# A Swin block on one core: first-norm statistics one unit further ahead and in pairs, the first fetch of a batch issued in the MLP, and ScalarE's rounding of returned rows placed between the two gelu groups

### What is the reference?

```python
def _ln(x, g, b):
    m = jnp.mean(x, axis=-1, keepdims=True)
    v = jnp.mean(jnp.square(x - m), axis=-1, keepdims=True)
    return (x - m) * jax.lax.rsqrt(v + EPS) * g + b
# x: (4, 256, 256, 96) f32; 3 heads of 32, windows of 8 x 8, shifted by 4
xs = jnp.roll(x, shift=(-SHIFT, -SHIFT), axis=(1, 2))
win = xs.reshape(B, H // WIN, WIN, W // WIN, WIN, C).transpose(0, 1, 3, 2, 4, 5).reshape(-1, WIN * WIN, C)
h = _ln(win, ln1_g, ln1_b)
q, k, v = (jnp.einsum('ntc,chd->nthd', h, w) + b for w, b in ((wq, bq), (wk, bk), (wv, bv)))
attn = jax.nn.softmax(jnp.einsum('nqhd,nkhd->nhqk', q, k) * (1.0 / np.sqrt(KD)), axis=-1)
o = jnp.einsum('nhqk,nkhd->nqhd', attn, v)
win = win + jnp.einsum('nqhd,hdc->nqc', o, wo) + bo
h2 = _ln(win, ln2_g, ln2_b)
win = win + jax.nn.gelu(h2 @ w1 + b1, approximate=False) @ w2 + b2
# windows back to (B, H, W, C), rolled by (SHIFT, SHIFT)
```

### Which lines change?

On VectorE, the attention stage takes the next batch's statistics of four units instead of three, and an MLP step j those of unit j + 4 instead of j + 3. On GpSimd, the finishes of the first norm all take pairs of units; in the MLP they stand in the even steps, the second norm's (now pairs as well, four instead of two of four units) in the odd steps 1 to 7, and both at the head of the step, ahead of the b2 add and the lower half. On ScalarE, the copy of the returned rows stands between the two gelu groups of a step, and `normalise1` undivided behind the second. On SyncE, the first fetch of the next attention stage is issued in step 13 of the MLP, and the wait for a batch's stores stands at the place of that fetch in the next stage, ahead of the first load.

```diff
--- before.py
+++ after.py
@@ -56,7 +56,7 @@
 GELU_AHEAD = FCHUNKS + 1
 LN_GROUP = 4
 LN_OPS = 9
-LN_CALLS = 15
+LN_CALLS = 16
 BLOCK = 32
 CBLOCKS = C // BLOCK
 TBLOCKS = P // BLOCK
@@ -330,9 +330,11 @@
                 for i in range(BATCH - 4, BATCH):
                     if i < BATCH - 1:
                         send_h1(batch + BATCH + i + 1, turned1_late)
+                    if i == BATCH - 3:
+                        for ready in h2T_ready:
+                            wait_apart(sp, ready, batch + BATCH - 1)
+                        fetch_h1(batch + BATCH + AHEAD, 1)
                     store(batch_row + i // 2, i % 2)
-
-                wait_apart(sp, stored, 16 * sum(LOAD_DMAS) * (batch_row + BATCH_ROWS))
 
             for n in range(6):
                 load_unit(n)
@@ -359,7 +361,10 @@
                 for s in range(BATCH):
                     if s in (10, 12, 14):
                         send_h1(batch + BATCH + (s - 10) // 2, turned1_early)
-                    fetch_h1(batch + s + 3, (s + 3) % 2)
+                    if s > 0:
+                        fetch_h1(batch + s + 3, (s + 3) % 2)
+                    else:
+                        wait_apart(sp, stored, 16 * sum(LOAD_DMAS) * batch_row)
                     row = batch_row + BATCH_ROWS + s // 2
                     load(row, row & (WROWS - 1), s % 2)
                     if s in (6, 9, 11):
@@ -369,6 +374,7 @@
                         n = (7, 10).index(s)
                         fetch_turned(batch + n, raw_early[n], n)
                 mlp_traffic(batch_row)
+            wait_apart(sp, stored, 16 * sum(LOAD_DMAS) * BATCHES * BATCH_ROWS)
 
         @block.gpsimd
         def _(pool):
@@ -482,7 +488,7 @@
                                         ALU.add).then_inc(b2_added, 1)
 
             FIRST_CALLS = 15
-            BATCH_0_CALLS = FIRST_CALLS + 9
+            BATCH_0_CALLS = FIRST_CALLS + 10
 
             def first_attention():
 
@@ -497,8 +503,8 @@
                         finish1(next(calls), s + 6, s + 6, 2)
                     if s == 10:
                         finish1(next(calls), BATCH, 0, 2)
-                    if s == 11:
-                        finish1(next(calls), BATCH + 2, 2, 1)
+                    if s == 12:
+                        finish1(next(calls), BATCH + 2, 2, 2)
                     if s == 3:
                         finish2(next(calls), 0, 0, 2)
                     if s in (5, 7, 11):
@@ -531,7 +537,7 @@
                     if s == 6:
                         normalise2(b, batch + 1, 1)
                     if s == 7:
-                        finish1(call + 2, batch + BATCH + 2, 2, 1)
+                        finish1(call + 2, batch + BATCH + 2, 2, 2)
                     if s == 8:
                         finish2(call + 3, batch + 2, 2, 2)
                     if s == 9:
@@ -556,20 +562,16 @@
                     finish2(call, batch + 6, 6, 2)
                     call = call + 1
                 for j in range(BATCH):
+                    if j in (1, 3, 5, 7):
+                        finish2(call, batch + j + 7, j + 7, 2)
+                        call = call + 1
+                    if j in (2, 4, 6, 8, 10, 12):
+                        finish1(call, batch + BATCH + j + 2, j + 2, 2)
+                        call = call + 1
                     if j < BATCH - 1:
                         add_b2(batch + j + 1)
                     if j < BATCH - 2:
                         copy_h2T_lower(b, j + 2, batch + j + 2, j % 2)
-                    if j in (1, 3, 5, 7, 9, 11):
-                        at = AHEAD + j - 1
-                        finish1(call, batch + BATCH + at, at, 2)
-                        call = call + 1
-                    if j == 12:
-                        finish1(call, batch + 2 * BATCH - 1, BATCH - 1, 1)
-                    if j in (2, 6):
-                        at = 8 + (j - 2)
-                        finish2(call, batch + at, at, LN_GROUP)
-                        call = call + 1
 
             mlp(0, first_attention(), True)
             with batches(mybir.EngineType.Pool, 1) as b:
@@ -769,18 +771,16 @@
             def absent(u):
                 return isinstance(u, int) and u < 0
 
-            def normalise1(u, index, tiles=range(TILES)):
-
-                if tiles[0] == 0:
-                    wait_apart(act, rstd1_ready, u + 1)
-                    if not (isinstance(u, int) and u == 0):
-                        wait_apart(act, h1_turned, u)
+            def normalise1(u, index):
+
+                wait_apart(act, rstd1_ready, u + 1)
+                if not (isinstance(u, int) and u == 0):
+                    wait_apart(act, h1_turned, u)
                 slot = u % SLOTS if isinstance(u, int) else u & (SLOTS - 1)
-                for t in tiles:
+                for t in range(TILES):
                     last = nc.scalar.activation(normed1[:, t, :], stream[:, slot, t * C:(t + 1) * C], ACT.Identity,
                                                 bias=shift1[:, index, t:t + 1], scale=rstd1[:, index, t:t + 1])
-                if tiles[-1] == TILES - 1:
-                    last.then_inc(ln1_ready, 1)
+                last.then_inc(ln1_ready, 1)
 
             def copy_hT_upper(u, parity, g):
 
@@ -917,12 +917,10 @@
 
                 def mlp_step(j, odd, norm):
                     gelus(batch + j, odd, 1)
+                    copy_h2T_upper(batch + j + 2, odd)
                     gelus(batch + j + 1, 1 - odd, 0)
                     if norm:
-                        normalise1(batch + BATCH + j + 1, j + 1, range(TILES // 2))
-                    copy_h2T_upper(batch + j + 2, odd)
-                    if norm:
-                        normalise1(batch + BATCH + j + 1, j + 1, range(TILES // 2, TILES))
+                        normalise1(batch + BATCH + j + 1, j + 1)
 
                 nc.scalar.preload_act_table_set("gelu_and_others")
                 gelus(batch, 0, 0)
@@ -1116,7 +1114,7 @@
                     if s == -4:
                         for halves in h2T:
                             constant_rows(*halves)
-                    if s + 8 < BATCH + AHEAD:
+                    if s + 8 < BATCH + AHEAD + 1:
                         first_statistics(s + 8)
                     if s + 5 < BATCH + AHEAD:
                         turn_h1(s + 5, turned1_early)
@@ -1138,7 +1136,7 @@
                 with dve.Fori(0, 1):
                     for s in range(6):
                         whole_step(s)
-                        if 2 <= s < 2 + AHEAD:
+                        if 2 <= s < 3 + AHEAD:
                             n = s - 2
                             statistics1(batch + BATCH + n, n, b * BATCH_ROWS + BATCH_ROWS + n // 2, n % 2)
                         if s == TURNS2[0]:
@@ -1171,18 +1169,19 @@
                     turn_h2(batch + j + 3, turned_late, False)
                     if turns:
                         turn_h1(batch + BATCH + j, turned1_late)
-                    statistics1(batch + BATCH + AHEAD + j, AHEAD + j, batch_row + BATCH_ROWS + row, half)
+                    if row is not None:
+                        statistics1(batch + BATCH + AHEAD + 1 + j, AHEAD + 1 + j, batch_row + BATCH_ROWS + row, half)
                     add_mlp(batch + j, 0)
                     copy_h2T_lower(b, j + 2, parity)
                     add_mlp(batch + j, 1)
 
                 for j in (0, 1, 2):
-                    mlp_step(j, j % 2, (j + 3) // 2, 1 - j % 2, False)
-                mlp_step(3, 1, 3, 0, True)
+                    mlp_step(j, j % 2, 2 + j // 2, j % 2, False)
+                mlp_step(3, 1, 3, 1, True)
                 with dve.Fori(2, 6) as k:
                     for odd in (0, 1):
-                        mlp_step(2 * k + odd, odd, k + 1 + odd, 1 - odd, True)
-                mlp_step(12, 0, 7, 1, True)
+                        mlp_step(2 * k + odd, odd, k + 2, odd, True)
+                mlp_step(12, 0, None, None, True)
                 for j in (BATCH - 3, BATCH - 2, BATCH - 1):
                     turn_h1(batch + BATCH + j, turned1_late)
                     add_mlp(batch + j, 0)
```

### What did one profiled run look like?

The page is one execution under the profiler, slowest core; times in us unless marked ns, Lnnn a source line. Parts: engine busy times, 40 slices in busy tenths (PEclk is TensorE's granted clock), DMA queues, the critical chain, the costliest instruction groups (busy, mean ns, idle before and its releaser), DMA issues.

```text
span 5498.5 us, 289773 instructions
## 1 busy us (share of the span) xinstructions
PE 4914.6 (89%) x109308; PEld 3995.0 (73%) x109308; DVE 4067.4 (74%) x9010; ACT 3932.1 (72%) x8309; POOL 3782.6 (69%) x4329
## 2 busy tenths in 40 slices
PE   6989989898898988989899898998989989898898
PEld 4677777777776777767777777777777777777776
DVE  7868768687686876868768687776867768677685
ACT  6867668686676866768677686776867768676686
POOL 6867757586575865758667586675866758677576
PEclk9999999999999999999999999999999999999999
DMA  4443333333333333333333334233343333433334
GB/s 123 115 140 95 118 110 107 128 99 123 102 112 126 92 130 101 107 128 98 130 94 114 122 97 138 88 119 116 94 142 95 117 110 101 141 90 124 101 106 135
DMA packets 374339, 622.21 MB, mean 113 GB/s; under 512 B 38745, under 2 KB 240826, under 8 KB 373882
## 3 DMA queue, kind: packets, MB, share of 16 engines
q1 hardware_dynamic: 372320, 617.89, 35.7%
q10 hardware_dynamic: 1562, 0.50, 0.0%
HBM read 309.96 MB, written 308.28 MB: 112 GB/s over the span
## 4 chain that ended last, share of the span: by engine, by line
PE 25%; POOL 21%; issue 19%; DVE 14%; ACT 11%; DMA 5%; ACTq 2%; SPq 2%; DVEq 2%; POOLq 1%
POOL rstd L424 8%; PE psum L610 6%; POOL probs L385 4%; DVE normed L1062 4%; PE psum L734 4%; PE psum L720 3%; DMA h_raw_odd<-turned_rows 3%; PE psum L627 3%; ACT normed L780 3%; PE psum L686 2%; PE psum L658 2%; PE psum L673 2%; DVE stream L1048 2%; DVE stats L965 2%; DVE normed L1069 2%
## 5 line engine op out<-in xcount | busy, mean ns | idle before, releaser
L780 ACT ACTIVATE normed<-stream,shift,rstd 128x96 f32 (+1 forms) x2176 | 828.1, 459 | 662.4 <-POOL shift L433 467.6
L1048 DVE TENSOR_TENSOR stream<-stream,psum 128x384 f32 (+1 forms) x1024 | 562.7, 550 | 511.2 <-PE psum L734 272.3
L392 POOL TENSOR_TENSOR hT_lower<-h_raw_odd,hT_upper 96x512 fp32r<-96x512 f32 x258 | 329.3, 1276 | 679.5 <-ACT hT_upper L792 675.6
L385 POOL TENSOR_TENSOR probs<-probs,prob_inv 128x512 f32<-128x512 f32 x771 | 781.9, 1040 | 0.0
L424 POOL TENSOR_TENSOR rstd<-variance,minus_half 128x16 f32<-128x16 f32 (+2 forms) x249 | 762.8, 3064 | 20.3
L965 DVE BATCH_NORM_STATS2 stats<-stream 128x6 f32 (+2 forms) x4224 | 716.0, 243 | 41.8 <-DVE stream L1048 36.4
L810 ACT ACTIVATE gelu_odd<-psum 128x512 f32<-128x512 f32 x768 | 422.5, 597 | 440.5 <-PE psum L658 435.2
L1019 DVE TENSOR_REDUCE row_max<-psum 128x8 f32<-128x512 f32 x771 | 521.4, 676 | 114.4 <-PE psum L643 114.4
L734 PEld LDWEIGHTS psum<-w_w,gelu_odd 128*64 128x64 f32 x12288 | 528.8, 141 | 80.1 <-issue 80.1
L720 PE MATMUL psum<-h2T_even_upper,w_split_upper 128*128 128x512 f32 x768 | 352.0, 458 | 252.6 <-DVE h2T_even_lower L1086 251.1
L734 PE MATMUL psum<-w_w,gelu_odd 128*64 128x96 f32 x12288 | 552.6, 251 | 19.7 <-ACT gelu_odd L865 19.7
(11 more groups left out here) (99 smaller groups left out, 11290.3 us busy)
## 6 DMA issues: line engine op xcount, KB each, us to landing
turned_rows<-probs SPq DMA_DIRECT2D x416, 384.0 KB, 2.4
h_raw_odd<-turned_rows SPq DMA_DIRECT2D x241, 384.0 KB, 3.9
stream<-in_x SPq DMA_DIRECT2D x272, 192.0 KB, 3.6
h_raw_even<-turned_rows SPq DMA_DIRECT2D x130, 384.0 KB
out<-stream SPq DMA_DIRECT2D x256, 192.0 KB
stream<-in_x SPq DMA_DIRECT2D x272, 180.0 KB
out<-stream SPq DMA_DIRECT2D x256, 180.0 KB
oT<-turned_rows SPq DMA_DIRECT2D x112, 384.0 KB
```

The costliest lines, as they stand in the source:

```text
L385: nc.gpsimd.tensor_tensor(block_h, block_h, inv, ALU.mult).then_inc(probs_ready, 1)
L392: nc.gpsimd.tensor_tensor(lower[:, tokens], h_raw[parity][0:C, tokens], upper[:, tokens], ALU.subtract).then_inc(hT_copied, 1)
L780: last = nc.scalar.activation(normed1[:, t, :], stream[:, slot, t * C:(t + 1) * C], ACT.Identity, bias=shift1[:, index, t:t + 1], scale=rs ...
L1048: nc.vector.tensor_tensor(part, part, psum[:, banks[g], 0:GROUP], ALU.add).then_inc(added, 1)
```

### How fast was the old version?

| what | value |
|---|---|
| time before, median of 3 | 5507.92 us (5507.32 to 5512.99) |
| profiled execution, its own time | 5503.1 us |
| its span | 5498.5 us |
| TensorE / VectorE / ScalarE / GpSimd busy | 89% / 74% / 72% / 69% |
| mean granted TensorE clock | 0.965 of full speed |
| chain that ended last, by engine | PE 25%, POOL 21%, issue 19%, DVE 14%, ACT 11%, DMA 5% |
| its largest line | POOL rstd L424, 8% |
| an MLP stage (2614 to 2781 us) | 167 us, TensorE busy 146.07 |
| an attention stage without its start (2800 to 2957.4 us) | 157.4 us, TensorE busy 151.30 |

### What did the forecast say?

No engine was full; a ring set the MLP's 10.8 us step. Gains of 272 us (MLP) and 90 (fetch), less 20 (attention), made about 340; less 100 for new waits, it expected 5270 us, range 5150 to 5420.

### Faster or slower?

The edit saved 8.6% of the run time.

The changed kernel took 5036.88 us (5036.1 to 5038.58), against 5508.31 us for the kernel before in the same comparison: ratio 0.9143, 95% interval 0.9127 to 0.9159, 471 us less. The prediction was 5270 us with a range from 5150 to 5420; the sign was right, the gain twice as large as forecast.

A forecast was written before the change was run, and what follows sets the result against it.

The forecast's parts named there:

- a ring of finish, copy and lower half: MLP stage: GpSimd's finish, ScalarE's copy behind normalise1 and GpSimd's lower half wait on each other, setting 10.8 us a step.
- the limit that it put on the gain in the MLP: MLP stage: TensorE's idle time allows at most 1.8 us a step; 17 us a batch, 272 us in 16 batches.
- eight steps at 1.0 us: MLP steps 1 to 8: GpSimd finishes a pair in every step, leaving 1.0 us of gain each, 8 us a batch.
- five later ones at 1.8 us: MLP, some five steps after step 8: each may win TensorE's idle 1.8 us, 9 us a batch.
- The 9.8 us: MLP steps 1 to 8: GpSimd's work a step with a pair finished in each, 6.7 + 1.84 + 1.29 us.
- the moved fetch: Stage boundary: issuing attention's first fetch in the MLP frees about 6 us, 90 us in 15 batches.
- The extra unit of statistics and the larger finish in attention: Attention stage: one more unit of statistics and a larger finish cost about 1.3 us a batch, 20 us.
- The 100 us taken off for new waits: Whole kernel: 100 us subtracted from the sum of about 340 us for new waits.
- VectorE, named as the likeliest: VectorE's in-order step, named above all others as a source of the new waits, within the 100 us taken off.
- The rival of the prediction: MLP: finishes ahead delay lower halves, fetches and gelus by 1 us in eight steps; about 5600 us; slower had chance 0.10.

### Why the gain was right in sign and twice the forecast

The main cause of the 471 us is that two waits for the same slow chain left TensorE's path in the MLP stage: GpSimd's finish of the first norm (6.7 us for a pair of units) no longer holds ScalarE's copy of the returned rows, nor does it stand behind that copy's lower half. TensorE's waits for VectorE's half of the remainder, which comes right behind that copy, fell from 270 us in the whole kernel to 22. With the reordered copy and finishes but without the moved fetch, an MLP stage fell from 162.1 to 138.6 us and the kernel took 5161.58 us, 342 us less than before. Moving the first fetch of the attention stage into the MLP brought the other 125 us, alone as well as on top.

The prediction said that a ring of finish, copy and lower half sets the MLP step, and that the change cuts it twice. That was right, and either cut alone opens more than half of it: the copy moved alone gained 226 us and the statistics and finishes moved alone 184 us. Together they gained 342, less than the sum of 410, since they cut the same ring. Each leaves a remainder that the other removes. With the copy alone, normalise1 still waited for a finish, 6.21 us in one step, with gelus queued behind it; that finish stood behind one of four units, 9.1 us long, which the change also splits. No run splits it alone, so its share is not known. With the finishes alone, the copy still stood behind a normalise1 that waited about 3 us for VectorE's transpose.

The step of the prediction that failed is the limit that it put on the gain in the MLP: 17 us a batch, 272 us in all, where 23.5 us a batch and 376 us (16 times 23.5) were measured. It added eight steps at 1.0 us, where GpSimd's work was to be the limit, and five later ones at 1.8 us, TensorE's idle time. Step by step (medians of 15 stages, a step from one second up projection to the next, counted from 0, in us):

```
steps of the MLP stage     1 to 4   5 to 8   9 to 13
before                       33.7     44.2      57.7
changed                      33.7     35.1      43.7
gain                          0.0      9.1      14.0
gain forecast                   8.0 (1 to 8)     9.0
```

The term that was mis-sized is that of the later steps: 14.0 us instead of 9. It took TensorE's idle time as all that could be won, 1.8 us a step, from a stretch in which TensorE was busy 35.95 of 43.2 us, 9.0 us a step. But that stretch ran at a granted clock of 0.93, and its busy time holds slow matmuls. In steps 9 to 13 TensorE's idle time fell by 9.6 us, close to the forecast, and its busy time fell too, from 47.1 to 42.7 us. One such stage, these five steps, before and then changed:

```profile
3045.40:3103.80 58.40, 47.65 (x572) 39.24 (x570) 35.81 (x65) 38.36 (x89) 37.17 (x47) 0.91 0.42 140
```

```profile
2492.50:2536.30 43.80, 42.81 (x573) 36.36 (x571) 33.70 (x62) 36.22 (x85) 40.23 (x36) 1.00 0.54 182
```

The clean step takes 8.41 us, and the trace of before showed it: steps 1 to 4 of its MLP stages ran at 8.41 us each, before the ring closed. The windows of before show the same stage in two parts:

```profile
2957.40:3000.00 42.60, 42.55 (x545) 36.73 (x547) 35.65 (x77) 29.67 (x58) 33.58 (x34) 1.00 0.38 130
3000.00:3119.50 119.50, 101.35 (x1285) 84.86 (x1281) 70.93 (x135) 76.20 (x172) 72.64 (x88) 0.93 0.40 135
```

In the first part TensorE has no gap and the full clock, in the second it has gaps and a granted clock of 0.93. The second part is not steady either: the steps in and around the stretch of 43.2 us took 16.0, 8.4, 10.8, 8.6 and 16.6 us. Over the whole kernel TensorE's busy time for the same matmuls fell by 120 us, from 4914.6 to 4794.1: part of what was won is not idle time but slow time that the gaps had made. The floor of 16 steps is 10.5 for the first and 8.41 for most others, about 136 us with the shorter last one; the changed stage takes 138.6.

The term of the eight steps came near its size, 9.1 instead of 8, by luck: both of its lengths were too long by 1.1 to 1.2 us. It let all eight start from 10.8 us, where they took 9.7 on average before (four of them 8.41), and it let them end at 9.8 us, where they took 8.6. The 9.8 us is GpSimd's work a step, in the eight steps with a finish each. GpSimd did go that slowly: in the changed kernel its lower halves ended 9.6 us apart on average over these eight steps, while TensorE made its second up projections 8.6 us apart. No up matmul waited for GpSimd's half, because GpSimd started with room. The time from the end of GpSimd's half to the up matmul that needs it went like this (medians of 15 stages):

```
unit of the batch      2    3    4    5    6    7    8    9   10   11   12
slack before, us     9.3  9.2  6.1  2.0  6.9  5.7  5.7  1.3  7.6  5.7  5.7
slack after, us      9.4  7.5  5.1  3.8  1.8  1.6  1.2  1.7  1.3  7.2  4.3
```

Eight steps ate 8.1 of the 9.4 us, and then the steps without a finish gave the room back. A rate that is too low for eight steps costs nothing while the debt fits into the slack; here it fitted with 1.2 us to spare. In a window of 38.80 us there, GpSimd was 94% busy (36.34 us) and TensorE still ran 38.68 us.

The other terms: the moved fetch was put at 6 us a batch and 90 us in all and gave 125. Its place in the chain was right, but it also removed the lower clock around the stall (0.85 in the 19 us of the boundary with the fetch late, 1.00 with it early), and the second attention step fell from 11.5 to 9.9 us as well as the first from 17.4 to 9.9. The extra unit of statistics and the larger finish in attention were put at 1.3 us a batch and cost 2.2 (attention stages of 179.3 us against 177.0, without the moved fetch). The 100 us taken off for new waits had no row behind their size and did not come: TensorE waited 2.2 us in a whole MLP stage, and VectorE, named as the likeliest, waited most for TensorE. The measured terms are 376 + 125 - 34 = 467 us. Against the forecast gain of about 240 us, the MLP makes 104 us of the difference, the 100 us taken off nearly as much, and the fetch 35; attention takes 14 back.

The rival of the prediction, late lower halves that hold up fetches and gelus and make the kernel slower (5600 us), did not happen for the reason in the table of slack, though only 1.2 us was left of it. ScalarE's copies did wait longer for their fetches, 11.0 us in an MLP stage where it was 0.4, but the 2.2 us that TensorE waited there show that this did not reach it.

The Trainium skill, Perfetto Trace Analysis, section Optimization Strategy, says to find the gaps on the engine to be filled, to follow each to the semaphore that it waits for, and to see how that dependency can start sooner. The trace agrees: the two gaps followed that way, the copy behind a 4.27 us wait and the fetch behind the wait for stores and the turn of SyncE's loop, are those whose removal gave the 342 and 125 us.

### What carries over to other kernels?

Before a slower engine's work per step is taken as the length of the step, measure how far ahead of its user it runs when the stretch begins, and how many steps the stretch has: the cost is the debt that exceeds this slack. Take the floor of the limiting engine from a stretch of the same stage where it runs without gaps at full clock, not from its busy time in a stretch with gaps. In an in-order queue, put work that others wait for ahead of work that itself waits, and try the parts of a reordering apart: two cuts of one ring do not add.

### What did the hardware show that was not expected?

A TensorE gap of 4.1 us was followed by 5.9 us at a mean granted clock of 0.71 (between the two levels of 1.2 and 2.4 GHz, so partly at the lower one), and a down projection of 5.81 us instead of 4.18: the gap cost 1.6 us more than its own length.

VectorE and GpSimd slow each other at some tensor-tensor operations with both inputs in SBUF. In the changed kernel VectorE's multiplication of 128x768 took 0.96 us beside a small GpSimd operation and 2.47 us beside GpSimd's b2 add. Of all 208, the 77 that ran mostly beside the b2 add took 2.53 us in the median and at least 2.39, the others at most 1.94. GpSimd's small operation (L439) took 0.82 us beside that multiplication and 0.22 with VectorE idle:

```profile
2477.77 0.96 DVE L1067 TENSOR_TENSOR normed<-normed,rstd 128x768 f32<-128x768 f32 x1
2478.00 0.82 POOL L439 TENSOR_TENSOR shift<-minus_mean,rstd 128x16 f32<-128x16 f32 x1
...
2487.06 1.85 POOL L487 TENSOR_TENSOR stream<-stream,b_all 128x768 f32 x1 [0.43 <-POOL rstd L430]
2487.25 2.47 DVE L1067 TENSOR_TENSOR normed<-normed,rstd 128x768 f32<-128x768 f32 x1
```

The Trainium skill, GPSIMD Engine Reference, section Specifications, says that GpSimd shares its SBUF interfaces with VectorE and contends with VectorE instructions that have two SBUF inputs; the 2.47 against 0.96 us agrees with it. No run here keeps the two apart, so what it costs the kernel is not shown.
